# An adjacency matrix built from tiles of two destinations instead of eight

**Profiler page.** How to read it: one execution, slowest core, us unless ns; L and a number is a source line. 1 busy time by engine, 2 the same in 40 slices (tenths; PEclk the granted TensorE clock), 3 DMA queues, 4 the chain that set the end, 5 groups by cost and what they waited for, 6 DMA issues and landing times. The chain is left out here.

```text
span 2682.1 us, 66622 instructions
## 1 busy us (share of the span) xinstructions
PE 2354.5 (88%) x21431; PEld 1870.7 (70%) x21431; DVE 1698.9 (63%) x4978; ACT 1643.2 (61%) x2405; POOL 1055.0 (39%) x1003
## 2 busy tenths in 40 slices
PE   0357888888879988998798999999999999999997
PEld 0345555555579987998435777777777777777776
DVE  8589999999941123002646666666666666666664
ACT  0059999999930002000246887888888788888874
POOL 3710000000000021001105777777777777777771
PEclk9879999999989987998557999999999999999997
DMA  5413333333379956996162111111111111111111
GB/s 170 144 78 132 132 136 139 132 132 132 132 289 364 363 208 227 357 360 249 68 263 97 50 50 49 50 49 49 49 50 49 49 50 49 49 50 49 49 49 34
DMA packets 101302, 346.77 MB, mean 129 GB/s; under 512 B 28132, under 2 KB 53524, under 8 KB 88724
## 3 DMA queue, kind: packets, MB, share of 16 engines
q1 hardware_dynamic: 65848, 280.36, 27.4%
q0 software_dynamic: 32384, 64.09, 9.1%
q10 hardware_dynamic: 3036, 1.93, 0.3%
HBM read 237.91 MB, written 120.60 MB: 134 GB/s over the span
## 5 line engine op out<-in xcount | busy, mean ns | idle before, releaser
L1467 POOL DMA_INDIRECT gathered_rows<-relation_rows,row_index x896 | 924.8, 1032 | 410.4 <-issue 410.4
L1584 PE MATMUL pair_bank<-general_hot_relation,src_index 128*128 128x392 bf16 x1824 | 473.8, 342 | 10.8 <-DVE general_hot_relation L1492 10.1
L1160 POOL DMA_INDIRECT pair_got<-pair_rows,pair_row x44 | 47.5, 1078 | 1096.4 <-SPq L1035 1083.6
L951 PE MATMUL sums<-parts,a_in 128*128 128x193 bf16 x4802 | 426.7, 250 | 32.7 <-DMA a_in<-adjacency 29.9
L619 DVE TENSOR_SCALAR key_hot_buf<-iota_keys,edge_fields_in 128x147 bf16<-128x147 f16 (+2 forms) x2107 | 450.3, 358 | 0.0
L951 PEld LDWEIGHTS sums<-parts,a_in 128*128 128x128 bf16 x4802 | 417.6, 142 | 42.3 <-DMA a_in<-adjacency 19.4
L1402 ACT CAST edge_fields_in<-pair_bank 128x784 f16<-128x784 f32 x456 | 337.9, 816 | 146.8 <-PE pair_bank L1584 146.7
L1402 ACT CAST s<-pair_bank 128x784 f16<-128x784 f32 x456 | 337.6, 816 | 75.2 <-PE pair_bank L1584 75.2
L659 PE MATMUL pair<-key_hot_buf,low_hot_buf 128*128 128x392 bf16 (+2 forms) x2352 | 356.2, 287 | 11.3 <-issue 5.5
L659 PEld LDWEIGHTS pair<-key_hot_buf,low_hot_buf 128*128 128x128 bf16 x2352 | 287.3, 144 | 101.6 <-DVE key_hot_buf L619 55.5
L1402 ACT CAST unit_a<-pair_bank 128x784 f16<-128x784 f32 x456 | 332.1, 816 | 0.0
(11 more groups left out here) (235 smaller groups left out, 3039.3 us busy)
## 6 DMA issues: line engine op xcount, KB each, us to landing
a_in<-adjacency SPq DMA_DIRECT2D x98, 1568.0 KB, 8.5
adjacency<-a_buf SPq DMA_DIRECT2D x98, 784.0 KB, 3.3
relation_rows<-tab SPq DMA_DIRECT2D x7, 2048.0 KB, 6.6
gathered_rows<-relation_rows,row_index POOLq DMA_INDIRECT x896
relation_rows<-tab SPq DMA_DIRECT2D x7, 1536.0 KB, 5.3
edge_rows<-edge_fields SPq DMA_DIRECT2D x2, 3144.0 KB, 19.3
pair_rows<-edge_fields SPq DMA_DIRECT2D x2, 2820.0 KB, 18.2
out<-s SPq DMA_DIRECT2D x1, 1536.0 KB
```

Of the source, the lines that this page charges most:

```text
L951: mm = t.matmul(bank[u][:, 0:cols], a_in[:, u, k::z.NB], m.parts[:, k, :], start=(k == 0), stop=(k == z.NB - 1))
L1467: g.indirect_dma_start(rows[:, k, j, :], None, table, bass.IndirectOffsetOnAxis(ap=m.row_index[:, at:at + 1], axis=0)).then_inc(rows_in[k] ...
L1584: mm = t.matmul(pair_bank[n % 2][:, c, 0:z.KEYS], low[:, n // BATCH % DEPTH, :, n % BATCH], keys[n // BATCH % DEPTH][:, n % BATCH, c * z.K ...
```

**Starting point.**

| what | value |
|---|---|
| median of 3 runs | 2684.99 us (2683.07 to 2685.52) |
| the profiled execution | 2684.05 us, its span 2682.1 us |
| PE / DVE / ACT / POOL busy | 2354.5 / 1698.9 / 1643.2 / 1055.0 us |
| copies of finished banks in `build` | 392, started from 161.3 to 748.1 us |
| window 200 to 300 us | PE 80.13, DVE 100.00, ACT 93.21, POOL 0.00 us; granted clock 1.00 |
| window 800 to 960 us (`aggregate`) | PE 155.86, DVE 17.34 us; DMA share 0.95 |

**Task.**

```python
# layer 0, twice (ReLU between): deg_out and deg_in are counted from the edges
norm = rsqrt(deg_out[src] * deg_in[dst])
msg  = (x[src] @ W1 + x[src] * x[dst] @ W2) * norm[:, None]
x    = x @ W1 + segment_sum(msg, dst)

# layer 1
hw   = einsum('nd,rdf->rnf', x, weight_r)
M    = segment_sum(hw[etype, src] / deg[dst][:, None], dst)
x    = where(deg > 0, relu(0.2 * x + 0.8 * M), x)
```

**Change tried.** Each tile now holds 128 consecutive edges that begin at or shortly before the first edge of two neighbouring destinations, so 3,136 tiles stand where 2,352 stood, and a key one-hot is 98 wide. Both one-hot matrices of sixteen tiles are made by one tensor compare each, in 16 bit, all on VectorE. Every tile is a matmul of its own, with no accumulation; eight fill the two banks that one copy empties. The loops of `build` are unrolled. Three fields of each edge are stored side by side in one array, and the gather reads it directly at offsets of 16 edges: eight blocks are gathered in `prepare`, the others from `build`, where TensorE turns them and takes the offset off with a one-row matmul, and ScalarE places them. The third field is the relation layer's, so the gathers in `convolve` go.

```diff
-ROW = 32
-GROUP_TILES = 3
-SPANS = ((0, 6), (0, 8), (5, 8))
+FIELDS = 3
+GOT = 8
+TURN = 256
...
 # prepare: loads, stores, gather
-                for ap, t, s in ((d.src, src_i, src_in), (d.dst, dst_i, dst_in), (d.etype, et_i, et_in)):
+                for ap, t, s in ((d.dst, dst_i, dst_in), (d.src, src_i, src_in), (d.etype, et_i, et_in)):
...
-                for f, t in enumerate((low, key)):
-                    sp.dma_start(d.scr[f, 0:z.EP].rearrange("(q e) -> q e", e=z.QE), t[:, :]).then_inc(scr_out, 16)
...
-                for f in range(2):
-                    rows = bass.AP(d.scr.tensor, f * z.SCR, [[ROW, z.TROWS], [1, P]])
-                    sp.dma_start(d.rows[:, f, :], rows).then_inc(rows_out, 16)
...
-                for i, f in enumerate((0, 2)):
-                    rows = bass.AP(d.scr.tensor, f * z.SCR + z.PBASE * PAIR_ROW, [[PAIR_ROW, z.PROWS], [1, P]])
-                    sp.dma_start(d.pair_rows[:, i, :], rows).then_inc(m.pair_rows_out, 16)
+                sp.dma_start(d.scr[0:z.EP * FIELDS].rearrange("(q e) -> q e", e=z.QE * FIELDS),
+                             field[:, :, :].rearrange("q e f -> q (e f)")).then_inc(scr_out, 16)
...
             def _(a):
+                a.wait_ge(et_in, 32)
                 a.dma_start(m.x[:, 0:z.NB - 1, :], d.x[0:(z.NB - 1) * P, :].rearrange("(b p) f -> p b f", p=P))\
...
-                g.iota(offset[:, :, :, :], pattern=[[z.KEYS * z.GB, z.NB], [z.KEYS, z.GB], [0, GROUP_TILES]],
-                       base=0, channel_multiplier=0, **small).then_inc(patterns, 1)
...
-                for ct in range(z.CT):
...
+                g.iota(m.pair_off[:, 0, :], pattern=[[-z.PCOLS, 2 * z.PB]], base=0, channel_multiplier=0, **small)
...
+                g.wait_ge(rows_known, 1)
+                g.wait_ge(scr_out, 32)
+                for b in range(GOT):
+                    gather_pairs(g, z, m, d, b)
...
+def gather_pairs(g, z, m, d, b):
+
+    width = P * FIELDS
+    g.indirect_dma_start(m.got[0:z.PB, b % GOT * width:(b % GOT + 1) * width], None,
+                         d.scr.rearrange("(r e) -> r e", e=PAIR_ROW * FIELDS),
+                         bass.IndirectOffsetOnAxis(ap=m.pair_row[:, b:b + 1], axis=0)).then_inc(m.got_in[b % GOT], 16)
+
+
+TILES = 16
+GROUP_PAIRS = 8
...
 # build, VectorE
-                    with v.Fori(0, z.NB) as b:
-                        for k in range(4):
...
-                            v.tensor_tensor(low[:, k % 2, :, :], m.iota_low[:, :, :],
-                                            bcast(m.low[:, bass.ds(z.CT * b + 12 * k, 12)], 1, [P, P, 12]),
-                                            ALU.is_equal).then_inc(low_hot, 1)
-                            for j in range(12):
-                                if j in scalar_tiles[k % 4]:
-                                    continue
-                                lo, hi = reach(j)
-                                ins = v.tensor_scalar(keys[:, k % 2, j, lo:hi], m.iota_keys[:, lo:hi],
-                                                      m.key[:, bass.ds(z.CT * b + 12 * k + j, 1)], None, ALU.is_equal)
...
+                    for n in range(z.PAIRS // TILES):
+                        if n % block_batches == 0:
+                            v.wait_ge(fields_placed, n // block_batches + 1)
+                        if n >= 2:
+                            v.wait_ge(group_made, (n - 1) * TILES // GROUP_PAIRS)
+                        at = slice(TILES * n, TILES * (n + 1))
+                        v.tensor_tensor(low[:, n % 2, :, :], m.iota_low[:, :, :],
+                                        bcast(m.pair_low[:, at], 1, [P, P, TILES]), ALU.is_equal)
+                        v.tensor_tensor(keys[:, n % 2, :, :], m.iota_low[:, 0:z.PCOLS, :],
+                                        bcast(m.build_key[:, at], 1, [P, z.PCOLS, TILES]), ALU.is_equal).then_inc(hots, 1)
...
 # build, TensorE
+                    def turn_fields(b):
+
+                        t.wait_ge(m.got_in[b % GOT], 16 * (b // GOT + 1))
+                        if b >= 2:
+                            t.wait_ge(fields_placed, b - 1)
+                        at = b % GOT * P * FIELDS
+                        odd = b % (TURN // P) * z.PB
+                        for f in range(FIELDS if b >= z.PAIR_BLOCK else FIELDS - 1):
+                            cols = slice(f * z.PB, (f + 1) * z.PB)
+                            mm = t.matmul(turn[b % 2][:, cols], m.got[0:z.PB, at + f:at + P * FIELDS:FIELDS],
+                                          m.ident[0:z.PB, 0:z.PB], start=True, stop=(f == 0))
+                            if f > 0:
+                                mm = t.matmul(turn[b % 2][:, cols], m.ones_row[0:1, :],
+                                              m.pair_off[0:1, f - 1, odd:odd + z.PB], start=False, stop=True)
+                        mm.then_inc(fields_turned, 1)
...
+                    for g in range(groups):
+                        t.wait_ge(hots, g * GROUP_PAIRS // TILES + 1)
+                        if g >= 2:
+                            t.wait_ge(copied, g - 1)
+                        for p in range(GROUP_PAIRS):
+                            at = g * GROUP_PAIRS + p
+                            k, j = at // TILES % 2, at % TILES
+                            col = p % 4 * z.PCOLS
+                            mm = t.matmul(bank[g % 2][:, p // 4, col:col + z.PCOLS], low[:, k, :, j], keys[:, k, :, j],
+                                          start=True, stop=True)
+                        mm.then_inc(group_made, 1)
+                        if g >= 1:
+                            t.wait_ge(copied, g)
+                            degrees_of(g - 1)
+                        if g % per_block == per_block // 2 and g // per_block + AHEAD < z.NB:
+                            turn_fields(g // per_block + AHEAD)
...
 # build, ScalarE
+                    for g in range(groups):
+                        b, q = divmod(g, per_block)
+                        if q % (per_block // 2) == 0 and b >= 1:
+                            a.wait_ge(stored[q // (per_block // 2)], 16 * b)
+                        a.wait_ge(group_made, g + 1)
+                        a.copy(a_buf[:, q, :].rearrange("p (c k) -> p c k", c=2), bank[g % 2][:, :, 0:z.KEYS]
+                               ).then_inc(copied, 1)
+                        if q == per_block // 2 + 1 and b + AHEAD < z.NB:
+                            place(b + AHEAD)
...
 # build, GpSimd
+                    for b in range(GOT, z.NB):
+                        g.wait_ge(fields_turned, b - GOT + 1)
+                        g.nop(nofuse=True)
+                        gather_pairs(g, z, m, d, b)
...
 # convolve
-        layout = PairLayout(nc, z, m, d, sem, ctx, layer)
...
-                layout.turn_all(t)
...
-                layout.gather(g)
```

More of the change, by code:

```diff
@@ L209, in prepare @@
     x_in, w_in, patterns = (sem(n) for n in ("x_in", "weights_in", "patterns"))
[L210 to L217, removed]
+    fields, scr_out, made = (sem(n) for n in ("fields_ready", "scratch_written", "constants_made"))
+    lists_ready, turned, bank_free = sem("lists_ready"), sem("turned"), sem("turn_bank_free")
     bad_ready, bad_made, pad_ready = sem("bad_ready"), sem("bad_summed"), sem("pad_ready")
-    pair_key_ready, pair_scr_out = sem("pair_key_ready"), sem("pair_key_written")
-    pair_hot, pair_counted, pair_copied, pair_total, total_copied, pair_prefix = (sem(f"pairs_{n}") for n in (
-        "hot", "counted", "copied", "total", "total_copied", "prefix"))
+    pair_hot, pair_counted, pair_copied, pair_total, total_copied, pair_prefix, rows_known = (sem(f"pairs_{n}") for n in (
+        "hot", "counted", "copied", "total", "total_copied", "prefix", "rows_known"))
     rem = z.E - (z.Q - 1) * z.QE
[L224 to L228, removed]
+    turns = [(f, t, min(4, z.QT - t)) for f in range(3) for t in range(0, z.QT, 4)]
     with ExitStack() as ctx:
@@ L242, in prepare @@
[L242 to L246, removed]
+        near_i, typed = idx[:, :].bitcast(I32), src
+        heads = z.QE // PAIR_ROW
+        pair_hi, pair_mid = sb("head_block", [z.Q, heads], I32), sb("head_pair", [z.Q, heads], I32)
@@ L342, in _ @@
+                g.iota(m.pair_off[:, 1, :], pattern=[[-z.PKEYS, 2 * z.PB]], base=0, channel_multiplier=0,
+                       **small).then_inc(patterns, 1)
+                g.wait_ge(rows_known, 1)
+                g.wait_ge(scr_out, 32)
+                for b in range(GOT):
+                    gather_pairs(g, z, m, d, b)
             @block.tensor
             def _(t):
[L344 to L356, removed]
-                        else:
-                            for f in range(2):
-                                for j in range(4):
-                                    at = (f * 4 + j) * z.NB
-                                    mm = t.transpose(turn[n % 4][:, at:at + z.NB], got[:, (k % 4) * 4 + j, f, :],
-                                                     m.ident[0:z.NB, 0:z.NB])
```

(164 more changed lines are left out.)

274 lines of the change are left out of this document (70 added, 204 removed).

**Effect.** The kernel now needs 10.7% more time.

The kernel became slower: 2971.74 us, median of 4 runs (2970.8 to 2973.22), against 2684.03 us for four runs of the kernel before; the ratio is 1.1072, 95% interval 1.1053 to 1.1091. The profiled execution's span is 2971.2 us, 289.1 more than before.

What follows compares the result with a forecast made beforehand. VectorE was taken to stay the limit of the adjacency stage, barely. From 2,685 us, 118 (adjacency), 60 (preparation) and 7 (convolutions) were subtracted to give 2,500 us, within 2,450 to 2,555; chance of faster 0.95.

Steps and rivals of the forecast that it cites:

- TensorE's share: Adjacency stage: sixteen short matmuls and four degree matmuls a batch need, with waits, about 2.2 us, just under VectorE's 2.4.
- The warning that was given: Adjacency stage: weight loads unhidden behind 98-column matmuls, 228 ns each; batch 5.0 us, stage 975, kernel 3,005; slower given 0.03.
- VectorE's price: Adjacency stage: two compares of 1.32 and 1.04 us, taken as 2.4 us a batch, 470 us in all, gain 118.
- barely: Adjacency stage: VectorE stays the limit at 2.4 us a batch, with TensorE and ScalarE close at about 2.2.
- Preparation: Before the adjacency stage: index pattern, overlapping-row copies and turned row groups go; first copy near 100 us instead of 161, gain 60.
- the stages behind the adjacency: After the adjacency stage: the convolutions lose their gathers, a gain of some 7 us.

**Why the prediction was wrong.**

The kernel was forecast at 2,500 us and measured 2,971.74. The main cause of the loss is the layout in which the new compares write: sixteen tiles interleaved, so that TensorE reads the moving operand of a tile's matmul (the one that streams past the loaded weights) with its columns 32 bytes apart, at 175 to 186 ns for 98 columns. With the columns read as neighbours and all else as it was, the kernel took 2507.8 us, the adjacency stage 472.5 us instead of 937.5. That run is a measurement and no remedy: it multiplies other columns than the tile's.

- **The step that failed: TensorE's share.** The forecast gave TensorE about 2.2 us for a batch of sixteen tile matmuls and four degree matmuls, and so left VectorE as the limit; it gave no working for the 2.2 us and no term for how the columns lie. Measured were 937.5 / 196 = 4.78 us: sixteen times 186 ns for the tiles, four times 315 ns for the degrees, and the rest for turning the fields and the gaps. With neighbouring columns TensorE was busy for 456.02 / 196 = 2.33 us a batch, so the 2.2 us would have held for an operand that lies contiguous, as those in the kernel before did.
- **How the loss divides.** A tile matmul takes 175 to 186 ns at either clock: 183 ns in the first microseconds after the clock had been raised on purpose, 175 at full clock in a run whose groups read their columns at several spacings, where neighbouring columns took 66. By 8 x (180 - 66) ns x 392 groups of eight tiles that is about 357 us (an estimate). The clock adds to it: it was 0.50 for the whole stage, and the two degree matmuls of a group took 0.63 us instead of 0.35, 392 times, another 110 us (an estimate too). Together 467 of the 481 us by which TensorE's busy time in the stage fell when the columns were read as neighbours (937.48 to 456.02); the remainder, in which the turning of the fields also got shorter, is not split further.
- **The low clock follows from the strided reads and is not the first cause.** Raised to 1.00 by dense matmuls before the loop, it was 0.50 again about four microseconds into it, and the kernel took 2975.57 us; with neighbouring columns as the only change it averaged 0.98 over the stage. Why strided reads bring it down is not shown. The trace calls TensorE busy for 937.48 of 937.50 us at 0.50, so a busy share in the profile does not tell that the clock is up. The Trainium skill ("TensorE: Matmul & The Clock Gate", Part 1) says that the default state is throttled and that activity releases the throttle; this trace does not agree as far as activity is read as the profile's busy time.
- **The warning that was given named the wrong mechanism.** The forecast's strongest way to slower was weight loads no longer hidden behind 98 columns, 228 ns a matmul and 3,005 us. That the time came close is luck. With the contiguous identity as the weights of every tile the kernel still took 2951.43 us, and with 196 columns streamed instead of 98 a matmul took 360 ns instead of 180: time went with the columns. The 228 ns were also misread as a price: they are a duration that overlaps with the next matmul's, and twelve tile matmuls of the kernel before, of 147 to 392 columns, took 1.64 us in a row, 137 ns each.
- **What was right.** VectorE's price held: 1,225 and 969 ns for the two compares against 1.32 and 1.04 us, and 472.5 / 196 = 2.41 us a batch with neighbouring columns, against 2.4. There VectorE still waited 46.3 of 300 us for TensorE, so the two were near a balance, as "barely" had it. Preparation gave 47.8 us of the 60 that were forecast (VectorE now waited 8.2, 8.7 and 4.2 us for the three edge arrays to land), the stages behind the adjacency 12.9 us against 7.
- **Turning the layout round did not pay as tried.** With the keys written tile by tile the key compare took 2,961 ns instead of 969 and the kernel 2847.57 us. That compare read its index pattern 32 bytes apart and its keys repeated; which of these, or the order of writing, costs the time was not separated, and a pattern laid in the new order was not tried. Whether four tiles interleaved, with columns 8 bytes apart, where a column costs half as much again as a neighbour (98 ns against 66) instead of 2.7 times, would keep both cheap was not tried.

The Trainium skill ("SBUF — State Buffer", Door 1: The DMA port swizzle) says that SBUF, the memory from which TensorE reads its operands, has lines of 16 bytes, that each access which crosses to a new line pays, and that a stride of 8 bf16 elements is free. The runs agree in that 16 and 32 bytes, where every column lies in another line, cost the same, 179 and 175 ns a matmul; they differ on what is free: 8 bytes already cost 98 ns against 66, and 8 elements cost the full 179.

**What to carry to other kernels.**

When a one-hot or any operand is built in interleaved batches for the builder's sake, follow it to its reader: a matmul's moving columns that lie 16 or 32 bytes apart cost 1.8 ns each here (those at 32 bytes at either clock), against 0.7 for neighbours at full clock. Price a matmul from a row whose operand lies the same way, not only from one of the same width. And where an engine shows 100% busy with a low granted clock, compare two kinds of its instructions per column before blaming the clock: here the kind that kept its time when the clock changed was the one whose operand lay apart.

**What the runs showed of the hardware that was not expected.**

- Reading the moving operand at 32 bytes a column costs 183 ns for 98 columns at a granted clock of 1.00 and 186 ns at 0.50; at 2 bytes, 66 ns at 1.00 and 84 ns at 0.50.
- Weights that lie 32 bytes apart cost little beside such a moving operand: 186 ns a matmul, and 180 ns with contiguous weights.
- A loop in which TensorE is shown busy without a gap ran at a granted clock of 0.50 for 937 us, and the same loop, entered at 1.00, was at 0.50 again by 121 us, about four microseconds later.
- In one run the recorded clock was 1.00 while 392-column matmuls took 520 ns, as at 0.50; durations are the safer witness.
- In the run with keys laid tile by tile a few of GpSimd's indirect gathers lasted 17.8 or 33.6 us, while the median was 904 ns and the mean of those between 200 and 500 us 6,146 ns; in the kernel after the mean was 902. VectorE's key compares beside them lasted 2.94 to 2.98 us throughout, so their length alone does not explain it; the cause is not shown.
